# Zero products in TensorE's gaps of the first stage, and a burst of one-column products divided, in a transformer block

## What was changed

A zeroed 128x512 fp16 tile is multiplied with itself into bank 7, which nothing else uses before the projections. Sixteen such products run before the first sum, and 62 more, in groups of 2, 4, 6 or 12, among the products of the first stage. The first layer of the t2 MLP, four groups of four fp32 products, each of which the trace counts as two, was issued in one piece after both halves of the first v projection; now one group goes before each half and two follow. VectorE and ScalarE do what they did.

```diff
-AFTER_QK = [("v", 0, 0), ("v", 0, 1), ("t2", 0), ("max", 0, 0), ...
+AFTER_QK = [("t2", 0, 0), ("v", 0, 0), ("t2", 0, 1), ("v", 0, 1), ("t2", 0, 2), ("t2", 0, 3), ("max", 0, 0), ...
...
+        zeros = sb("zeros", [P, S], F16)
...
         def _(pool):
+            nc.gpsimd.memset(zeros[:, :], 0.0).then_inc(zeros_set, 1)
             nc.gpsimd.memset(ones[:, :], 1.0).then_inc(ones_set, 1)
...
+            def keep_busy(n):
+
+                for _ in range(n):
+                    nc.tensor.matmul(bank[7], zeros[:, 0:P], zeros[:, :], start=True, stop=True)
+
...
-            def t2_layer(n):
-
-                ps, filled = ring_turn("t2", n)
+            def t2_layer(n, m=KT - 1):
+
+                if n or m == 0:
+                    ps, filled = ring_turn("t2", n)
+                else:
+                    k, _ = RING[("t2", 0)]
+                    ps, filled = ring[k], ring_filled[k]
                 if n == 0:
                     pe.wait_ge(t2_in, 16)
-                    mm = mlp_layer(1, 0, ps, range(KT))
+                    mm = mlp_layer(1, 0, ps, [m], m)
+                    if m < KT - 1:
+                        return
...
+            pe.wait_ge(zeros_set, 1)
+            keep_busy(16)
             pe.wait_ge(ones_set, 1)
             for k in range(KT):
                 pe.wait_ge(abs_done, k + 1)
                 mm = nc.tensor.matmul(bank[5][:, 0:1], ones[:, :], absum[:, k:k + 1], start=(k == 0), stop=(k == KT - 1))
+                if k < KT - 1:
+                    keep_busy(4)
             mm.then_inc(abs_summed, 1)
             pe.wait_ge(vecs_in, 16)
             pe.wait_ge(t1_in[0], 16)
-            mlp_layer(0, 0, bank[0], range(KT - 1))
+            for m in range(KT - 1):
+                mlp_layer(0, 0, bank[0], [m], m)
+                keep_busy(4)
...
             sum_squares(0, bank[3])
             mlp_layer(0, 0, bank[0], [KT - 1], KT - 1).then_inc(mlp1, 1)
+            keep_busy(2)
             broadcast(0, bank[4])
+            keep_busy(6)
             pe.wait_ge(t1_in[1], 16)
             pe.wait_ge(silu_done, 1)
-            mlp_layer(0, 1, bank[1], range(T1_WHOLE))
+            for m in range(T1_WHOLE):
+                mlp_layer(0, 1, bank[1], [m], m)
+                keep_busy(4)
             sum_squares(1, bank[3])
+            keep_busy(6)
             pe.wait_ge(t1_lo, KT)
             pe.wait_ge(z_split, 2)
             layer(bank[1], T1_WHOLE, range(2 * KT - T1_WHOLE),
                   [(lambda k, m, p=p: t1_split[:, p, k, m * P:(m + 1) * P], z16[:, q, :]) for p, q in PARTS]).then_inc(mlp2, 1)
             broadcast(1, bank[5])
+            keep_busy(12)
...
```

More of the change, by code:

```diff
@@ L66, in ring_uses @@
     uses = [("proj", m, r, c) for m, r in PAIRS_KQ for c in range(2)]
-    uses += [use[0:2] for use in AFTER_QK if use[0] in ("mt", "t2") or use[0] == "v" and use[2] == 0]
+    uses += [use[0:2] for use in AFTER_QK if use[0] == "mt" or use[0] == "t2" and use[2:] in ((), (0,)) or use[0] == "v" and use[2] == 0]
     for h in range(H):
@@ L81, in after_step @@
     return [("mt", g) for g in MT_STEP if MT_STEP[g] == h]
-AFTER_QK = [("v", 0, 0), ("v", 0, 1), ("t2", 0), ("max", 0, 0), ("max", 0, 1), ("max", 1, 0), ("v", 1, 0), ("max", 1, 1), ("v", 1, 1),
+AFTER_QK = [("t2", 0, 0), ("v", 0, 0), ("t2", 0, 1), ("v", 0, 1), ("t2", 0, 2), ("t2", 0, 3), ("max", 0, 0), ("max", 0, 1), ("max", 1, 0), ("v", 1, 0), ("max", 1, 1), ("v", 1, 1),
             ("max", 2, 0), ("max", 2, 1), ("t2", 1), ("max", 3, 0), ("v", 2, 0), ("max", 3, 1), ("v", 2, 1), ("max", 4, 0), ("t2", 2),
@@ L243, in block_kernel @@
         wp_in, staged_qkvo, t1_in, t2_in = sems("wp_in", KT), sems("staged_qkvo", 4), sems("t1_in", 2), sem("t2_in")
+        zeros_set = sem("zeros_set")
         ones_set, half_set, memory_set = sem("ones_set"), sem("half_set"), sem("memory_set")
@@ L777, in maxima_row @@
                 nc.scalar.copy(mrow[96:128, g % 2, :], ring[k][:, :].bitcast(F16)[96:128, 0:S]).then_inc(ring_free[k], 1)
-            for kind, n, *part in AFTER_QK[3:]:
+            for kind, n, *part in AFTER_QK[6:]:
                 if kind == "v" and part == [1]:
@@ L1090, in _ @@
             dve.sem_inc(ring_free[k], 1)
-            for use in AFTER_QK[3:]:
+            for use in AFTER_QK[6:]:
                 if use[0] == "max":
```

## The program it belongs to

```python
# S = D = 512, 16 heads of 32, d_ff = 2048, one batch element per core
x = rmsnorm(x) * (1 + scale) + shift            # scale, shift = int8(cond) @ ternary(w_proj).T + b_proj
def ada(x, w, t):                               # t: the two-layer MLP t1 or t2
    scale, shift = split(silu(cond @ t.w1 + t.b1) @ t.w2 + t.b2)
    return rms(x) * w * (1 + scale) + shift
nx = ada(x, w_norm1, t1)
q, k, v = nx @ wq + bq, nx @ wk + bk, nx @ wv + bv
q, k = rope(q), rope(k)
x = x + softmax(q @ k.T / sqrt(32)) @ v @ wo + bo
nx = ada(x, w_norm2, t2)
x = x + (gelu(nx @ w_gate) * (nx @ w_up)) @ w_down
```

## The kernel as it stood

| | |
|---|---|
| median of 3 runs | 309.55 us (309.3 to 311.4) |
| the profiled execution, its own time | 307.04 us |
| its span on the slowest core | 304.9 us |
| busy: TensorE, its weight loads, VectorE, ScalarE | 90%, 44%, 60%, 47% |
| granted TensorE clock of the cores, mean | 0.983 to 0.994 |
| chain that ended last: TensorE, VectorE, DMA, ScalarE | 72%, 11%, 7%, 5% |

### Profiler output for the unedited kernel

One profiled execution on the slowest core, in us unless ns is written; L12 is line 12 of the kernel. 1 busy time (PEld: TensorE's weight loads), 2 busy tenths in 40 slices (PEclk: granted clock), 3 DMA queues, 4 the chain that ended last, 5 costly groups with the idle time before them and its releaser, 6 DMA issues.

```text
span 304.8 us, 3806 instructions; the slowest of 8 cores (302.6 to 304.9 us)
## 1 busy us (share of the span) xinstructions
PE 275.5 (90%) x1420; PEld 134.5 (44%) x1420; DVE 181.5 (60%) x284; ACT 142.5 (47%) x226; POOL 12.4 (4%) x26
## 2 busy tenths in 40 slices
PE   0379959999999998999998898999999999999995
PEld 0279933446445443222323453444444444444442
DVE  0195979897999578862427769973525343431113
ACT  1624756543416475768877715651515151421110
POOL 0002100000000002010100020000000000000000
PEclk9999999998799999999999899999999999999999
DMA  3999998199920050004904132196000000000003
GB/s 103 340 342 337 333 312 249 34 121 121 121 32 9 19 206 0 19 0 117 313 3 156 52 110 97 25 335 260 4 1 0 0 2 0 0 2 0 0 0 138
DMA packets 8272, 32.86 MB, mean 108 GB/s; under 512 B 1184, under 2 KB 4896, under 8 KB 6176
## 3 DMA queue, kind: packets, MB, share of 16 engines
q1 hardware_dynamic: 8256, 32.64, 38.0%
HBM read 27.92 MB, written 1.05 MB: 95 GB/s over the span
## 4 chain that ended last, share of the span: by engine, by line
PE 72%; DVE 11%; DMA 7%; ACT 5%; issue 2%; SPq 2%; POOL 0%; DVEq 0%; ACTq 0%; POOLq 0%
PE ring L417 19%; PE pair L652 13%; PE pair L417 12%; PE ring L539 9%; DVE mx L1071 4%; DMA mods_w<-in_t 4%; PE pair L425 3%; PE pair L509 3%; PE pair L507 3%; DMA attn_area<-qhl 2%; PE pair L549 2%; PE pair L609 2%; PE pair L458 2%; PE ring L609 2%; ACT osb L798 1%
## 5 line engine op out<-in xcount | busy, mean ns | idle before, releaser
L1071 DVE TENSOR_REDUCE mx<-pair 128x1 f32<-128x512 f32 x64 | 39.4, 682 | 7.5 <-PE pair L507 7.2
L652 PE MATMUL pair<-hT,attn_area 128*128 128x512 f16 x192 | 43.6, 379 | 0.0
L417 PE MATMUL pair<-nx,attn_area 128*128 128x512 f16 x168 | 38.1, 379 | 1.0 <-DVE nx L1017 0.5
L417 PE MATMUL ring<-nx,attn_area 128*128 128x512 f16 x168 | 37.4, 379 | 0.0
L791 ACT ACTIVATE probs<-pair 128x512 f32<-128x512 f32 x64 | 33.1, 603 | 2.8 <-PE pair L509 2.5
L539 PE MATMUL ring<-probs,v 128*64 128x512 f32 x128 | 31.0, 604 | 2.1 <-ACT osb L798 2.0
L652 PEld LDWEIGHTS pair<-hT,attn_area 128*128 128x128 f16 x192 | 18.8, 98 | 22.7
L417 PE MATMUL ring<-nx,wqkvo 128*128 128x512 f16 x96 | 24.0, 416 | 3.3 <-DVE nx L1015 3.1
L417 PEld LDWEIGHTS pair<-nx,attn_area 128*128 128x128 f16 x168 | 16.0, 98 | 22.0 <-DVE nx L1017 2.9
L872 ACT CAST hT<-qb 128x512 f16<-128x512 f32 x16 | 9.9, 618 | 33.4 <-DVE qb L1223 32.0
L417 PEld LDWEIGHTS ring<-nx,attn_area 128*128 128x128 f16 x168 | 16.4, 98 | 19.8
(11 more groups left out here) (141 smaller groups left out, 349.7 us busy)
## 6 DMA issues: line engine op xcount, KB each, us to landing
mods_w<-in_gud SPq DMA_DIRECT2D x4, 1536.0 KB, 9.2
mods_w<-in_t SPq DMA_DIRECT2D x1, 3072.0 KB, 15.1
attn_area<-qhl SPq DMA_DIRECT2D x24, 128.0 KB, 6.9
stage<-in_gud SPq DMA_DIRECT2D x2, 1536.0 KB, 7.7
probs<-in_gud SPq DMA_DIRECT2D x2, 1536.0 KB, 8.2
probs<-in_w_proj SPq DMA_DIRECT2D x4, 512.0 KB, 9.2
mods_w<-in_t SPq DMA_DIRECT2D x1, 2048.0 KB, 19.1
attn_area<-in_wqkvo SPq DMA_DIRECT2D x2, 1024.0 KB, 23.8
```

Source lines behind the costliest of these rows:

```text
L417: mm = nc.tensor.matmul(ps, lhs(p, k), rhs(q, k), start=(k == 0 and p + q == 0), stop=(k == KT - 1 and (p, q) == PARTS[-1]))
L652: mm = nc.tensor.matmul(bank[m], wdn[:, f // GF % 4, p, f % GF, m * P:(m + 1) * P], hT[:, q, f % 3, :], start=(f == 0 and p + q == 0), sto ...
L1071: nc.vector.tensor_reduce(mx[:, h, t:t + 1], bank[n], AX_X, ALU.max).then_inc(bank_free[n], 1)
```

## Timing with the edit

The kernel now needs 1.1% more time.

The change makes the kernel slower: 314.17 us median (311.63 to 314.95) against 309.88 us (309.3 to 311.4), six runs each. The ratio is 1.0113, 95% interval 1.0075 to 1.0151, which is +3.5 us (+2.3 to +4.7). The time lies outside the range that was forecast, on the other side. Two of these runs of the change, and some runs of kernels further down, fell into a slower state of the chip; all ratios, and the times given under the experiments, come from the other runs alone.

A forecast was written before the change was run, and what follows sets the result against it. Up to about 88 us TensorE was taken to set the end only in parts, with VectorE nearly full behind the projections. The terms, -1.8 + 0.1 = -1.7 us, gave 307.8 us from 309.55, between 305.2 and 309.9.

The forecast's parts named there:

- TensorE ran at 1.2 GHz in the first stage before: Up to about 50 us: TensorE runs at 1.2 GHz whatever the granted clock says; fp32 products 0.219 us against 0.118 later.
- expect the zero products to keep it at 2.4 GHz: From 16.85 us to the split layer: 38 zero products take 8.4 us, given back by 80 fp32 products; mlp2 within 0.3 us.
- the sums of the ternary scale end 0.3 us later, under slack: First sums, before the conditioning: they end some 0.3 us later, under slack.
- the second broadcast shrinks by 0.9 us: Second broadcast, 2.05 us before: it shrinks by 0.9 us, of which VectorE gets 0.7.
- the projections start about 2.4 us earlier: After the first projection, becoming paced by its inputs: the next one starts about 2.4 us earlier, VectorE's 0.7 included.
- 1.8 should reach VectorE's maxima over the scores: Behind the projections: 0.7 + 1.1 = 1.8 us reach the stacking transfers and the maxima.
- The 0.93 us of idle time on VectorE: VectorE behind the projections: nearly full, 0.93 us idle from 56 to 60 us and about 0.2 elsewhere.
- the divided burst holds the clock and is worth nothing: Split burst: removes much of the stretch at granted 0.50; VectorE's maxima set the end for 8.38 us, gain about 0.
- The way to the other side that was named: Silu to split layer: 18 zero products at 0.43 us delay it over 7 us, about 316 us; slower by over 1%: 0.09.

The follow-up runs named there:

- the second profile: The change again with no further edit, on the second chip, against the kernel before on that chip: 312.87 us, ratio 1.0113.

## Review

### Why the prediction was wrong

The main cause of the measured outcome: the zero products stand in front of the conditioning and run at 1.2 GHz there, not at 2.4, so that they lengthen the path instead of paying for themselves. In the trace after the change (slowest core), 12 of them between the columns of the first MLP layer take 0.43 us each, 5.2 us on the chain of waits, and the `emb` step, VectorE's first of the conditioning, starts at 28.0 us instead of 23.6 (median of the cores). With every zero product left out and the burst divided, the kernel took 1.0018 of the time before. Taking out these 12 alone brought the `emb` step back to 24.2 us, and the ratio from 1.0121, with all zero products and the burst whole, to 1.0052. For the other 0.5% the traces show two places, which no run parts: the 2 and 6 zero products around the first broadcast, 3.4 us at the slow rate, less what later products gain, and those between the first sums, which delay VectorE.

- That TensorE ran at 1.2 GHz in the first stage before, though the profile's granted clock says 1.00: right. The fp32 one-column products there take 0.219 us each (5.25/24) and later 0.118 (3.78/32). In the first projection of the kernel before, products of one kind stand 0.427 us apart at first and 0.216 us afterwards, with the change of rate between 45 and 50 us on all eight cores. The Trainium skill, "TensorE: Matmul & The Clock Gate", Part 1, says that the slow clock is the default state and that activity releases it. The trace agrees with the first half, for the slow rate stands from the first products on (the first pair of fp32 products took 0.56 us, against 0.35 behind 16 zero products); the rate rose only in the first projection, though TensorE had been marked busy nearly throughout from 17 to 40 us.
- "I ... expect the zero products to keep it at 2.4 GHz", with 38 of them at 0.22 us each, 8.4 us, paid for by the fp32 products: this is the step that failed. On the slowest core the first 20 of these 38, up to 36 us, took up to 0.43 us each, and the fp32 products among them got no faster. They were slow as well where no zero product ran earlier and the granted clock read 1.00 (0.43 us each, and 1.0196 of the time before). Only the 18 behind the silu did what was forecast: with their 32 fp32 products they take 3 x 0.88 + 1.32 + 4 x 0.79 = 7.1 us, and the fp32 products alone took 5.25 + 1.87 = 7.1 before.
- That the sums of the ternary scale end 0.3 us later, under slack: wrong in both. On the slowest core VectorE's mean of the weights started at 16.33 us instead of 15.12, as the 12 zero products between the sums ran at the slow rate in part. And there is little slack: without the 12 zero products of the first layer, core 4 had the mean at 17.16 us and the `emb` step 7.9 us behind it with no gap on VectorE, as before the change (15.35 and 23.24 us).
- That the second broadcast shrinks by 0.9 us: right, from 2.05 to 1.14 us. That the projections start about 2.4 us earlier, of which 1.8 should reach VectorE's maxima over the scores: sized for the slowest core alone. With the last 12 zero products alone the projection's result came 1.3 us earlier and the maxima 0.4 us (medians of the cores). The 0.93 us of idle time on VectorE that the forecast counted on was that of the slowest core in one execution; two more cores had as much and three had none, and where there is none VectorE splits weights without a gap from 47.6 us on whatever TensorE does. The latest start of the maxima came down from 77.7 to 76.1 us, near the forecast, but the kernel took 0.9982 (0.9954 to 1.0011) of the time before, which shows no gain.
- That the divided burst holds the clock and is worth nothing: right. Alone it took 1.0018 (0.9989 to 1.0047), with the granted clock at 1.00 from 72 to 78 us on seven of eight cores.
- The way to the other side that was named, zero products at 0.43 us each and about 316 us, is what happened, in another place: it was put at the 18 behind the silu, where the rate was full, and happened in the 20 ahead of it. The prediction gives no row for its expectation that the zero products keep TensorE fast, and the sum took it as settled. The 16 at the start do bring it up (5.2 us, less than 16 times 0.43), but 3.7 us without work and then one-column products follow, and on the slowest core the granted clock falls to 0.50 at 11.4 us.

### What to carry to other kernels

Products that are there only to keep TensorE's clock belong where TensorE waits, not between products that something waits for: at the slow rate, which is the very case they are meant for, each costs double. Price them at the slow rate first, and let the fast rate be the bonus. That holds for a wait too: 12 of them in a wait of some 3 us ran until 1.3 us after the input had come on one core. Before counting what a faster stage gives, look at the engine behind it on several cores: here the slack that the slowest core showed stood on three cores of eight, and the median core could gain 0.4 us where the slowest gained 1.6.

### What the runs showed of the hardware

- TensorE can be busy and slow for long. Before the change it is marked busy 4.00 of 4.00 us from 20 to 24 and from 24 to 28 us, with one-column products, and its fp32 ones stand about 0.21 us apart up to 36 us (slowest core). Without the early zero products it ran one-column and zero products in turn from 16.6 us on, and the zero products still stood 0.43 us apart up to about 35 us; from 36 us on they took half of that (core 4).
- The profile's granted clock reads 1.00 at times when TensorE runs at half rate: from 20 to 26 us without the early zero products, with 0.43 us per 512-column product. The spacing of products of one kind tells the rate; that column alone doesn't.
- Fillers can make the cores differ. In the profiles with zero products from the start on, the granted clock falls on every core at 9 to 12 us and comes back at different times; with the zero products and the burst whole the `emb` step starts between 24.5 and 29.1 us on the eight cores of one execution, in the kernel before between 23.0 and 24.0. The slowest core sets the time.
- A third level, 0.81, for 5 to 15 us between 202 and 225 us, on the second chip and in the first profile of the change, and in none of four kernels on the first chip. In the first profile of the change cores 4 to 7 show it for some 15 us and cores 0 to 3 for 5 to 7 us; in the second profile, on the second chip, it is the other way round. The Trainium skill, "TensorE: Matmul & The Clock Gate", Part 1, tells of a peak-current limiter: once three cores of a die run dense matmuls, the whole die goes to 13/16 (0.8125) of the clock within about 5 to 20 us, and stays there while the load lasts. The trace agrees in the level, and in that the two dies differ. It does not agree in time: all eight cores run large products from 50 us on, mostly at a granted 1.00, and are back at 1.00 by 225 us with TensorE still fully busy (20.00 of 20.00 us from 220 to 240 us on the slowest core of the first profile).
